# A chain of four conditional layers: rotary tables made during the second layer, and the fourth adapter of every tile fetched through three buffers

**Profile.** The page is one execution under the profiler, slowest core; times in us unless marked ns, Lnnn a source line. Parts: engine busy times, 40 slices in busy tenths (PEclk is TensorE's granted clock), DMA queues, the critical chain, the costliest instruction groups (busy, mean ns, idle before and its releaser), DMA issues.

```text
span 1199.8 us, 27884 instructions
## 1 busy us (share of the span) xinstructions
PE 1169.6 (97%) x8138; PEld 1033.7 (86%) x8138; DVE 852.4 (71%) x1752; ACT 687.0 (57%) x1646; POOL 725.3 (60%) x565
## 2 busy tenths in 40 slices
PE   7987999999999989999999999999999999999998
PEld 5734888888888889999999999999999998788887
DVE  7586777778676888778788788887888878632222
ACT  4165444444444487777777777777777778421111
POOL 1120999999999955555555565555655556444443
PEclk9998999999999999999999999999999999999999
DMA  9356544344436589999999999999999999876774
GB/s 341 126 178 206 173 135 131 89 135 131 136 87 198 154 229 291 308 298 293 307 297 294 305 294 299 295 293 308 298 297 298 292 338 321 253 229 207 222 218 120
DMA packets 253874, 282.62 MB, mean 236 GB/s; under 512 B 56038, under 2 KB 208614, under 8 KB 253831
## 3 DMA queue, kind: packets, MB, share of 16 engines
q1 hardware_dynamic: 237318, 233.52, 66.5%
q10 hardware_dynamic: 16512, 48.58, 13.3%
HBM read 235.74 MB, written 46.27 MB: 235 GB/s over the span
## 4 chain that ended last, share of the span: by engine, by line
PE 85%; DVE 2%; ACT 1%; DMA 1%; issue 1%; SPq 1%; ACTq 0%; DVEq 0%
PE pa_pair L1212 18%; PE pa_pair L109 17%; PE pa_pair L110 17%; PE pa_pair L111 17%; PE pa_pt L1187 10%; PE pa_pair L1219 3%; PE pa_pair L1274 3%; DMA inv_scratch<-att_invT 1%; PE pa_pt L1193 1%; SPq L618 0%; DVE att_k_lo L1410 0%; DVE att_neg L1353 0%; DVE att_q_hi L1372 0%; DVE out_o_lo L1519 0%; DVE att_pT L1405 0%
## 5 line engine op out<-in xcount | busy, mean ns | idle before, releaser
L1588 ACT ACTIVATE att_prob<-att_neg,att_nmax 128x544 f32<-128x544 f32 x256 | 192.1, 751 | 114.9 <-DVE att_nmax L1353 89.3
L1353 DVE CUSTOM_DVE_ANT_1 att_neg<-att_mask,pa_pair 128x576 f32<-128x576 f32 x255 | 191.5, 751 | 81.8 <-PE pa_pair L111 76.6
L1131 POOL TENSOR_TENSOR att_k_lo<-all_room_a,att_k_hi 128x544 fp32r<-128x544 f32 x123 | 165.8, 1349 | 136.2 <-ACT att_k_hi L1614 136.2
L1131 POOL TENSOR_TENSOR att_k_lo<-att_kT,att_k_hi 128x544 fp32r<-128x544 f32 x128 | 173.9, 1359 | 106.0 <-ACT att_k_hi L1614 106.0
L1405 DVE COPY att_pT<-pa_pt 128x512 f32<-128x512 f32 x256 | 175.8, 687 | 29.5 <-PE pa_pt L1187 29.5
L109 PE MATMUL pa_pair<-prj_wt_hi,early_xT_lo 128*128 128x512 f32 (+1 forms) x512 | 179.9, 351 | 3.8 <-DVE prj_wt_lo L1415 3.8
L110 PE MATMUL pa_pair<-prj_wt_lo,early_xT_hi 128*128 128x512 f32 (+1 forms) x512 | 174.3, 340 | 0.0
L111 PE MATMUL pa_pair<-prj_wt_hi,early_xT_hi 128*128 128x512 f32 (+1 forms) x512 | 172.7, 337 | 0.0
L109 PE MATMUL pa_pair<-att_k_hi,att_q_lo 128*128 128x288 f32 x510 | 168.2, 330 | 1.2 <-POOLq L1135 1.2
L1187 PE MATMUL pa_pt<-all_ident,att_prob 128*128 128x128 f32 x1024 | 157.1, 276 | 0.2 <-DVE att_pT L1405 0.2
L110 PE MATMUL pa_pair<-att_k_lo,att_q_hi 128*128 128x288 f32 x510 | 146.8, 288 | 0.0
(11 more groups left out here) (163 smaller groups left out, 2643.2 us busy)
## 6 DMA issues: line engine op xcount, KB each, us to landing
all_room_a<-in_k_cache_t SPq DMA_DIRECT2D x256, 128.0 KB, 6.1
att_kT<-in_k_cache_t SPq DMA_DIRECT2D x256, 128.0 KB, 6.7
all_room_b<-in_L_cond_v_cache SPq DMA_DIRECT2D x136, 128.0 KB, 4.1
q_scratch<-prj_qst SPq DMA_DIRECT2D x64, 256.0 KB
att_vc<-in_L_cond_v_cache SPq DMA_DIRECT2D x128, 128.0 KB, 4.0
att_vc<-in_L_cond_v_cache ACTq DMA_DIRECT2D x128, 128.0 KB, 5.3
all_room_a<-o_scratch SPq DMA_DIRECT2D x31, 512.0 KB, 3.7
all_room_a<-inv_scratch SPq DMA_DIRECT2D x31, 512.0 KB, 5.4
```

The source lines that it names most:

```text
L1131: g.tensor_tensor(k_lo[j % SPLITS][:], kT[j // HK % 2][:, :, j % HK, :], f32(k_hi[j % SPLITS][:]), ALU.subtract).then_inc(k_split, 1)
L1353: v.tensor_tensor_reduce(halves[0], halves[1], scores_of(j, n)[:, :, 0:KA], 1.0, 3.0e38, ALU.add, ALU.min, nmax[j % 2][:]).then_inc(maxed, 1)
L1588: act.activation(prob[j // GROUP % 2][:, j % GROUP, :], neg[j % 2][:, 0:KEYS], ACT.Exp, bias=nmax[j % 2][:, 0:1], scale=-1.0, accum_out=to ...
```

**Old kernel.**

- time, median of 3: 1204.88 us (1204.79 to 1205.1)
- the profiled execution's own time, and its span: 1201.59 us, 1199.8 us
- TensorE busy over the span: 97%
- last matmul of the second layer begins: 61.31 us
- first product of each tile in the third layer: 64.75, 71.44, 76.03, 82.27, 86.86, 92.62, 97.83, 102.84 us
- fetches issued on the SyncE queue (tiles 1 to 7): 62.52 (two), 76.00, 80.59, 86.82, 91.42, 97.17 us; median 5.6 us to landing
- sequence lengths (`len_i`) in use by VectorE: from 42.97 us
- first matmul of the fourth layer: 111.84 us, after 3.84 us without one
- granted TensorE clock, 62 to 107 / 107 to 112 / 112 to 117 / 117 to 120 us: 1.00 / 0.76 / 0.56 / 1.00
- VectorE and ScalarE busy from 76.0 to 80.5 us: 3.91 and 3.81 us

**Reference program.**

```python
x = x + einsum('bct,bcd->bdt', x, L0_weights[itok_B_0_15])
x = x + einsum('bsi,oi->bso', x, W) \
      + einsum('bsr,or->bso', einsum('bsi,bir->bsr', x, lora_A[itok_B_0_2]), lora_B_w) * 0.5
x = x + einsum('bsi,boi->bso', x, L2_weight[itok_B_3_7])      # 8 matrices of 512 x 512, one per sequence
# fourth layer
q, k, v = x @ Wq.T, x @ Wk.T, x @ Wv.T                        # 32 query heads, 8 key heads of 128
q, k = rmsnorm(q, q_norm_w), rmsnorm(k, k_norm_w)
freqs = (cache_seqlens[:, None] + arange(32))[..., None] * inv_freq
q, k = rope(q, cos(freqs), sin(freqs)), rope(k, cos(freqs), sin(freqs))
x = x + attention(q, k, v, k_cache[block_table], v_cache[block_table], cache_seqlens) @ Wo.T
```

**Change tried.** The small loads for the rotary tables move from the SyncE queue, where they stood behind the large weights, to ScalarE's, after the split of the second layer's weights. The reduction of the angles, the sines and the first three steps' copies of the adapters move to the start of the second layer in the order of VectorE and ScalarE. The fourth adapter of tile 0 is fetched too, as soon as all eight table products are made, into a third buffer that lies on the space of `w1n`, where the angles were; the ring has three buffers, and the shares of the copies are the same for every tile.

```diff
--- before.py
+++ after.py
@@ -121,7 +121,8 @@
         w1n = m.sb("w1n", [P, KC, H])
         at_w1 = nc.sbuf_base
         w1 = m.sb("w1", [P, 2, KC, H], F32R)
-        fetched = [Region(nc, "lay", at_w1 + i * 4 * KC * H, 4 * KC * H).sb(f"fetched{i}", [P, KC, H]) for i in range(2)]
+        fetched = [w1n] + [Region(nc, "lay", at_w1 + i * 4 * KC * H, 4 * KC * H).sb(f"fetched{i}", [P, KC, H]) for i in range(2)]
+        RING = len(fetched)
         w1_hi, w1_lo = w1[:, 0], w1[:, 1]
         at_a = nc.sbuf_base
         a_n = m.sb("a_n", [P, KC, LR])
@@ -192,7 +193,8 @@
         reduced = m.sem("reduced")
         trig_done = m.sem("trig_done")
         x3_out = m.sem("x3_out")
-        w2_fetched = [m.sem(f"w2_fetched{i}") for i in range(2)]
+        tables_made = m.sem("tables_made")
+        w2_fetched = [m.sem(f"w2_fetched{i}") for i in range(RING)]
 
         uses = [("L0", 0)]
         for t in range(TT):
@@ -217,12 +219,11 @@
             return {"low": low_ready, "lowT": lowt_ready, "x2T": x2_turned}[kind], i + 1
 
         FETCHED = BT - 1
-        BY_ACT, BY_DVE = (((1,), (1, 3), (1,), (1, 3)), ((1,), (1, 2), (1,), (1,))), (((0, 2, 3), (0, 2), (0, 2, 3), (0, 2)), ((0, 2), (0,), (0, 2), (0, 2)))
+        BY_ACT, BY_DVE = ((1,), (1, 2), (1,), (1,)), ((0, 2), (0,), (0, 2), (0, 2))
 
         def share_of(share, g):
 
-            t, k = divmod(g, KC)
-            return share[min(t, 1)][k]
+            return share[g % KC]
 
         def picks_done(share, g):
 
@@ -230,8 +231,8 @@
 
         def weights_of(t, b, k):
 
-            if t and b == FETCHED:
-                return fetched[(t - 1) % 2][:, k, :]
+            if b == FETCHED:
+                return fetched[t % RING][:, k, :]
             return picked[(t * KC + k) % SLOTS][b]
 
         def multiplied(g):
@@ -281,25 +282,22 @@
                 for e in range(NE):
                     sp.dma_start(w2t[:, e], inp["w2_t"][e].rearrange("(k p) o -> p k o", p=P)).then_inc(w2_in, 16)
                 load_head(sp, inp, 0, wn0, w_in)
-                sp.wait_ge(w1_hi_done, KC)
-                sp.wait_ge(w1_lo_done, KC)
-                sp.dma_start(inv[:], inp["rope_inv_freq"].partition_broadcast(P)).then_inc(rope_in, 16)
-                sp.dma_start(nw[:, 0, :], inp["L3_cond_q_norm_w"].partition_broadcast(P)).then_inc(rope_in, 16)
-                sp.dma_start(nw[:, 1, :], inp["L3_cond_k_norm_w"].partition_broadcast(P)).then_inc(rope_in, 16)
-                sp.dma_start(len_i[:], inp["itok_B_207_1644"].partition_broadcast(P)).then_inc(rope_in, 16)
                 def fetch(t):
 
                     a = adapter[t]
-                    sp.dma_start(fetched[(t - 1) % 2][:], inp["w2_t"][bass.ds(a, 1)].rearrange("a (k p) o -> p (a k) o", p=P)).then_inc(w2_fetched[(t - 1) % 2], 16)
-
+                    sp.dma_start(fetched[t % RING][:], inp["w2_t"][bass.ds(a, 1)].rearrange("a (k p) o -> p (a k) o", p=P)).then_inc(w2_fetched[t % RING], 16)
+
+                sp.wait_ge(idx_in, 32)
                 adapter = adapters(mybir.EngineType.SP, FETCHED)
+                sp.wait_ge(tables_made, 8)
+                fetch(0)
                 sp.wait_ge(written, pos_of[("L1", TT - 1)] + 1)
                 fetch(1)
                 fetch(2)
                 for t in range(TT):
                     sp.wait_ge(x_new, 2 * TT + t + 1)
-                    if t and t + 2 < TT:
-                        fetch(t + 2)
+                    if t + RING < TT:
+                        fetch(t + RING)
                     sp.dma_start(x3_d[t], x[:, t, :]).then_inc(x3_out, 16)
                 sp.wait_ge(x3_out, 16 * TT)
                 sp.wait_ge(w_in, 16)
@@ -335,7 +333,7 @@
 
                 def table(i, half, values, weights):
                     w = weights.rearrange("p (a d) -> p a d", a=1).broadcast_to([P, TT, HALF])
-                    g.tensor_tensor(tabs[:, i, :, half], values, w, ALU.mult)
+                    g.tensor_tensor(tabs[:, i, :, half], values, w, ALU.mult).then_inc(tables_made, 1)
 
                 for i in range(2):
                     table(2 * i, lo, cos, nw[:, i, lo])
@@ -389,8 +387,7 @@
                         end(u, pe.matmul(bank[:], low_t[:, i, :], bw_t[:], start=False, stop=True))
                     elif kind == "L2":
                         pe.wait_ge(x2_turned, i + 1)
-                        if i:
-                            pe.wait_ge(w2_fetched[(i - 1) % 2], ((i - 1) // 2 + 1) * 16)
+                        pe.wait_ge(w2_fetched[i % RING], (i // RING + 1) * 16)
                         for k in range(KC):
                             g = i * KC + k
                             pe.wait_ge(picked_act, picks_done(BY_ACT, g))
@@ -434,11 +431,16 @@
                         if j == 0:
                             act.wait_ge(w1_in, 16)
                         act.activation(w1_hi[:, j, :], w1n[:, j, :], ACT.Copy).then_inc(w1_hi_done, 1)
-                    elif kind == "L1" and j == TT - 4:
+                    elif kind == "low" and j == KC:
+                        act.wait_ge(w1_lo_done, KC)
+                        act.dma_start(inv[:], inp["rope_inv_freq"].partition_broadcast(P)).then_inc(rope_in, 16)
+                        act.dma_start(len_i[:], inp["itok_B_207_1644"].partition_broadcast(P)).then_inc(rope_in, 16)
+                        act.dma_start(nw[:, 0, :], inp["L3_cond_q_norm_w"].partition_broadcast(P)).then_inc(rope_in, 16)
+                        act.dma_start(nw[:, 1, :], inp["L3_cond_k_norm_w"].partition_broadcast(P)).then_inc(rope_in, 16)
+                    elif kind == "L1" and j == 0:
                         act.wait_ge(reduced, 2)
                         for angles in trig:
                             act.activation(angles, angles, ACT.Sin).then_inc(trig_done, 1)
-                    elif kind == "L1" and j == TT - 3:
                         adapter = adapters(mybir.EngineType.Activation)
                         act.wait_ge(w2_in, 16 * NE)
                         for g in range(SLOTS):
@@ -523,11 +525,8 @@
                         labels()
                     if u == ("L1", 0):
                         angles()
-                    if u == ("L1", 2):
                         reduce(0, 0.0, 0.0)
-                    if u == ("L1", 3):
                         reduce(1, 0.25, 0.5 * np.pi)
-                    if u == ("L1", TT - 1):
                         adapter = adapters(mybir.EngineType.DVE)
                         dve.wait_ge(w2_in, 16 * NE)
                         for g in range(SLOTS):
```

**Forecast.** TensorE was taken to set the third layer's end and to bound everything after it; 4.0 us from tile 0 and 4.0 from the later tiles took 1204.9 to 1196.9 us; predicted 1196.8, range 1194.2 to 1199.6.

**Outcome.** Change in run time: -0.53%.

The changed kernel took 1198.55 us (median of 19 executions), the kernel before 1205.05 us beside it. The ratio is 0.9947, with a 95% interval of 0.9932 to 0.9962: 6.4 us less (0.0053 x 1205), with an interval of 4.6 to 8.2 us.

What follows compares the result with a forecast made beforehand.

Steps and rivals of the forecast that it cites:

- The waits of the later tiles: Third layer, tiles behind tile 0: four waits for late-issued fetches vanish with a third buffer, removing 4.0 us.
- Tile 0: Third layer's first tile: starts 1.3 us earlier and runs in 3.45 us instead of 6.1, giving 4.0 us.
- The two gains as separate terms: Third layer: 4.0 us from tile 0 and 4.0 us from later tiles simply add, 1204.9 to 1196.9 us.
- The lead of the fetches: Before tile 0: its fourth adapter's first fetch, issued at about 57 us and taking 5.6 us, just arrives in time.
- the 10 us delay: Small loads land after 45 us, first fetch at about 75 us, tile 0 10 us late: about 1207 us; slower, 0.03.
- The clock after the hand-over: Clock at 0.56 from 112 to 117 us, behind the hand-over to the next stage; cost of some 2 us unchanged.

Runs made afterwards that it cites:

- the early preparation alone: Kernel before with only the small loads on ScalarE's queue and angles, sines and first copies at the second layer's start; two buffers; ratio 0.9990.
- the tables last: Kernel before with GpSimd's eight table products held back until the last adapter product; 1210.37 us in one execution beside 1205.62 us.
- the filled wait: The early preparation alone plus three TensorE products without result in the wait for tile 3's fetch; ratio 0.9969 to the kernel before.

**Why the prediction was right, and where it was not.**

The prediction was 1196.8 us from 1204.9, in a range of 1194.2 to 1199.6, and faster with a chance of 0.94. Measured were 1198.55 us beside 1205.05, a ratio of 0.9947 (0.9932 to 0.9962).

**Main cause.** The kernel got faster mainly because the third buffer took TensorE's waits for the fetched adapters, 4.27 us, out of the third layer. Before the change, the fetch of a tile's fourth adapter could go out only when the tile two places before it had freed one of two buffers, and TensorE waited for its landing. With a third buffer the fetch of tile 3 goes out 9.0 us before its first use instead of 6.3, and tiles 1 to 7 start within 27.13 us instead of 31.40, about every 4.6 us without a wait for a fetch. The third buffer alone, put into the kernel before, gave a ratio of 0.9958 (0.9944 to 0.9972), some 5.1 us, where the whole change beside it on the same chip gave 0.9943 (0.9917 to 0.9970); the whole change without it gave 0.9991 (0.9957 to 1.0025). These intervals overlap, so the shares are read from the stretch from tile 0's turned input to the first matmul of the fourth layer: 49.68 us before, 42.01 with the whole change (41.89 in a second profile), 43.52 with the third buffer alone and 47.56 with the whole change but two buffers. The rest of the gain is tile 0: its slow copies, which ran beside GpSimd's products right before TensorE needed them, now run during the second layer.

**The waits of the later tiles: right.** They were sized at 4.0 us from four waits, 1.57, 1.10, 0.55 and 0.78 us, and put down to fetches although the trace names copies of VectorE and ScalarE as releasers. Measured were 4.27 us. With the third buffer alone these waits were gone, while the copies kept their work and places.

**Tile 0: the mechanism right, the term somewhat large.** It was said to wait for VectorE's copies, slowed by GpSimd's table products beside them, and to lose 4.0 us by that. With GpSimd's products held back until the end of the third layer the five copies took 1.77 us instead of 6.41 from the same place in the order. The Trainium skill, "SBUF — State Buffer", section "Who interferes with whom", says that a copy in a two-port mode and a GpSimd operation exclude each other for the whole instruction; the trace agrees: beside products of 1.33 us each (10.67 / 8) the copies went at 1.28 us each, about one for each product, and alone at 0.35. In the profiled pair tile 0 gave 3.42 us, 0.6 us less than its term: it began 0.25 us later behind its turned input than forecast (1.49 us instead of 1.24), took 3.57 us instead of 3.45, and tile 1 followed 0.2 us later behind it than before (0.80 us instead of 0.59). Against the profile of the third buffer alone, whose tile 0 has the old order and took 7.37 us, it gave only 1.5 us. There the sequence lengths happened to be in use 1.6 us earlier than before and the tables ended 1.9 us earlier, so part of this term hangs on when loads land that stand behind large ones.

**The two gains as separate terms: the step that did not hold.** The prediction added 4.0 us for tile 0 and 4.0 us for the later tiles. The sum held, 7.67 us in the third layer of the profiled pair, because both parts were in. But the early preparation alone, with two buffers, gave a ratio of 0.9990 (0.9960 to 1.0020): tile 0 was 3.44 us shorter, tile 3 then waited 2.99 us for its fetch, TensorE's clock fell to 1.2 GHz, and tiles 1 to 7 took 35.79 us instead of 31.40. Of those 4.4 us, 2.8 were the clock and 1.4 the longer wait of tile 3, 2.99 us instead of 1.57. With GpSimd's table products held back instead, where tile 0 was 3.46 us shorter as well, the clock stayed and tiles 1 to 7 took 32.78 us, so 2.1 us were kept. A faster tile 0 is worth its whole term only when the fetches behind it can follow.

**The lead of the fetches: right in kind.** The tables were expected to be ready at about 57 us and the first fetch to arrive just in time. The lengths were in use from 35.96 us (forecast: about 33; 42.97 before), the tables were ready at 58.61 us, the fetch went out at 58.78, and tile 0 started at 64.07, 1.49 us after its turned input; with that adapter copied instead of fetched it was 1.34 us. So it arrived as tightly as said, and the 10 us delay that was named as the way to a slower kernel did not come. That case was priced at 1207 us; by its own terms it comes to about 1208.5 (1196.9 + 75 - 63.4).

**The clock after the hand-over: left out, small.** It was taken as unchanged. Half speed lasted some 5.5 us instead of 4.7, about 0.4 us more. The 8.0 us forecast and the 6.6 us between the spans differ by a term for tile 0 that was 0.6 us too large, one for the later tiles that was 0.3 us too small, 0.42 us lost ahead of the third layer and 0.65 us lost behind it, of which the clock is 0.4. The last two are no larger than what differs between executions of the same code: over the eight profiles the third layer began between 61.93 and 63.00 us, 0.6 us apart in two kernels with the same code up to there, and the part behind it took 2.6 us more in a second profile of the changed kernel than in the first.

**Open.** Why the fetch of tile 3 took 7.2 to 7.7 us from issue to first use in the three kernels with two buffers, a fast tile 0 and copies for it, and 6.27 us before, was not tried. The trace shows longer times up to the landing: with the early preparation alone the two fetches issued between 68 and 84 us took a median of 7.4 us to landing, and 5.8 us before. The part behind the third layer varies from 1088.0 to 1096.6 us between profiled executions (on more than one chip) whose code is the same there, more than any part of this change; in the longest one TensorE waited 6.4 us in the output stage for VectorE's splits, against 2.1 us before.

**What to carry to other kernels.**

Where a stream of transfers goes through a ring, compare the time that the ring leaves from the issue of a fetch to its first use with the time from issue to landing. Here a fetch took about 5 to 8.5 us to landing; with two buffers TensorE waited and started 5.7 to 6.4 us after the issue, and 9 us was enough with three. Mend that first; speeding up the work ahead of such a ring turns part of what it wins into a longer wait (1.4 of 3.5 us here), and a longer single wait may cost TensorE's clock on top. Put copies of VectorE that TensorE waits for where GpSimd is quiet, or, as here, where a slow copy is hidden behind other matmuls.

**What the runs showed of the hardware that was not expected.**

- A short standstill of TensorE may or may not bring the lower clock. Behind 2.99 and 2.03 us without a matmul it was granted 0.50; behind 2.87, 1.87 and 1.81 us it stayed at 1.00. Around the hand-over's 3.84 or 3.85 us it fell to 0.50 in each of the seven profiles that have it, and with the tables last, whose hand-over lasts 10.94 us, as well. What decides between the two was not found.
- One fall cost about 2.8 us: with the early preparation alone, the four steps of tile 3 took 6.40 us instead of 3.57. Behind the filled wait the fall came at tile 5, which took 5.23 us, 1.7 us more.
- A fetch of one megabyte took from 5.1 to 8.5 us from issue to landing in the kernel after. From tile 3 on a fetch goes out 8.8 to 9.2 us ahead of its first use there, which hides that spread.
